# Routed expert stages of a twelve-stage kernel: results scattered to the tokens' order instead of gathered

**Trace summary.** How to read it: one execution, slowest core, us unless ns; L and a number is a source line. 1 busy time by engine, 2 the same in 40 slices (tenths; PEclk the granted TensorE clock), 3 DMA queues, 4 the chain that set the end, 5 groups by cost and what they waited for, 6 DMA issues and landing times.

```text
span 3777.5 us, 55703 instructions
## 1 busy us (share of the span) xinstructions
PE 3004.9 (80%) x19168; PEld 1903.0 (50%) x19168; DVE 2153.2 (57%) x5908; ACT 1531.0 (41%) x3837; POOL 267.6 (7%) x416
## 2 busy tenths in 40 slices
PE   4599998559978879998989963925566398999699
PEld 4444444546746734435756743913466244544344
DVE  1277776129748746757758752446423555566445
ACT  2366666135735624554645721201111122355222
POOL 2100000110000000000000003030022000011000
PEclk9899999779989988998999986966778699899699
DMA  4300000150100100001100113720054053000054
GB/s 134 114 1 1 1 1 1 64 162 9 38 28 7 33 17 1 1 1 36 25 23 19 38 59 95 204 74 3 36 172 143 18 119 96 1 1 1 4 118 107
DMA packets 98566, 189.52 MB, mean 50 GB/s; under 512 B 14976, under 2 KB 61184, under 8 KB 93696
## 3 DMA queue, kind: packets, MB, share of 16 engines
q1 hardware_dynamic: 89824, 168.76, 16.0%
q0 software_dynamic: 7424, 16.86, 1.4%
q10 hardware_dynamic: 1056, 0.52, 0.1%
HBM read 148.53 MB, written 20.53 MB: 45 GB/s over the span
## 4 chain that ended last, share of the span: by engine, by line
PE 66%; DVE 15%; POOL 5%; DMA 4%; issue 4%; ACT 3%; DVEq 3%; SPq 0%; POOLq 0%; ACTq 0%
PE ps L1589 6%; PE ps L937 5%; PE ps L1332 4%; PE ps L951 3%; PE ps L658 3%; PE ps L965 3%; PE ps L1600 3%; PE ps L633 3%; PE ps L645 3%; PE ps L2163 3%; PE ps L2231 2%; POOL slots_in L333 2%; POOL arena L339 2%; PE ps L2186 2%; DMA arena<-in_l_w 2%
## 5 line engine op out<-in xcount | busy, mean ns | idle before, releaser
L951 PE MATMUL ps<-arena 32*128 32x512 f32 (+3 forms) x1024 | 328.4, 581 | 9.9 <-ACT arena L1069 9.6
L937 PE MATMUL ps<-arena 32*128 32x512 f32 (+3 forms) x1024 | 327.4, 592 | 10.0 <-DVE arena L1120 4.9
L1069 ACT ACTIVATE arena<-ps 128x512 f32<-128x512 f32 (+3 forms) x384 | 198.9, 549 | 271.3 <-DVE ps L1156 139.8
L1589 PE MATMUL ps<-xT,arena 128*128 128x512 f32 x544 | 257.8, 598 | 1.4 <-ACT arena L233 1.4
L2138 PEld LDWEIGHTS ps<-ident,arena 128*128 128x128 f32 x1536 | 185.6, 200 | 80.0 <-DVE arena L2416 76.1
L2138 PE MATMUL ps<-ident,arena 128*128 128x128 f32 x1536 | 197.3, 287 | 34.9 <-DVE arena L2416 31.1
L764 DVE TENSOR_REDUCE arena<-ps 128x2 f32<-128x1024 f32 x128 | 156.6, 1223 | 114.6 <-PE ps L633 110.2
L2304 ACT ACTIVATE arena<-arena 128x128 f32<-128x128 f32 x512 | 198.2, 390 | 3.6 <-DVE arena L2432 3.4
L937 PEld LDWEIGHTS ps<-arena 32*128 32x128 f32 x1024 | 146.4, 197 | 105.5 <-DVE arena L1123 60.3
L2128 PE MATMUL ps<-arena,xT 128*128 128x512 f32 x384 | 185.1, 624 | 9.6 <-DMA arena<-in_lf_scales 7.5
L1622 ACT ACTIVATE arena<-ps 128x512 f32<-128x512 f32 x136 | 81.2, 597 | 264.3 <-PE ps L1589 264.3
(11 more groups left out here) (302 smaller groups left out, 6235.8 us busy)
## 6 DMA issues: line engine op xcount, KB each, us to landing
arena<-in_l_w SPq DMA_DIRECT2D x80, 512.0 KB, 4.3
arena<-gates_dram SPq DMA_DIRECT2D x64, 512.0 KB, 6.5
arena<-in_l_w SPq DMA_DIRECT2D x48, 514.0 KB, 4.7
arena<-arena SPq DMA_DIRECT2D x128, 128.0 KB, 2.4
arena<-slots_in SPq DMA_DIRECT2D x32, 256.0 KB, 2.9
arena<-in_l_w SPq DMA_DIRECT2D x34, 192.0 KB, 2.4
slots_out<-arena SPq DMA_DIRECT2D x20, 260.0 KB, 5.5
slots_in<-arena POOLq DMA_DIRECT2D x16, 256.0 KB, 11.1
```

The lines of the kernel that those rows point to most:

```text
L937: pe.matmul(k.ps[:, MAX_BANKS[mm % len(MAX_BANKS)], 0:cols], b["q"][group(j), g, bt * SEQ + t * P:bt * SEQ + (t + 1) * P], b["k"][group(j) ...
L951: o = pe.matmul(k.ps[:, bank, first:SEQ], b["k"][group(j), g, bt * SEQ + t * P:bt * SEQ + (t + 1) * P], b["q2"][group(j), it % 2, first:SE ...
L1069: a.activation(to[:, first:SEQ], k.ps[:, bank, first:SEQ], ACT.Exp).then_inc(k.sem("fa_exp"), 1)
L1589: o = pe.matmul(k.ps[:, 4 + 2 * (step % 2) + half, :], weights(step)[:, half * P:(half + 1) * P], k.xT[:, g * GROUP:(g + 1) * GROUP], star ...
```

**Timings so far.**

- time, median of 3 runs: 3770.1 us (3768.15 to 3774.14)
- the profiled execution: its own time: 3779.29 us
- the profiled execution: its span: 3777.5 us
- granted TensorE clock over the span: 0.883 of full speed
- busy share: PE, DVE, ACT, POOL: 80%, 57%, 41%, 7%
- chain that ended last, by engine: PE 66%, DVE 15%, POOL 5%, DMA 4%, issue 4%, ACT 3%
- on it, POOL at line 333 (scatters), at line 339 (gathers): 2%, 2%

**Computes.**

```python
def _L0_ffn_ref(hidden_states, gate_w, w1, b1, w2, b2):          # ffn0, x = x + 0.5 * this
    gate_probs = jax.nn.softmax(x @ gate_w.T, axis=-1)
    expert_idx = jnp.argmax(gate_probs, axis=-1)
    expert_w = jnp.take_along_axis(gate_probs, expert_idx[:, None], axis=1)[:, 0]
    for e in range(n_experts):
        ye = jax.nn.relu(x @ w1[e] + b1[e]) @ w2[e] + b2[e]
        out = out + jnp.where((expert_idx == e)[:, None], ye * expert_w[:, None], 0.0)

def _L2_ffn_ref(s, W_in, in_norm_w, Wr, expert_bias, Wg, Wu, Wd, enorm_w, out_norm_w, W_out):   # ffn2
    h = rmsnorm(x @ W_in.T, in_norm_w)
    logits = h @ Wr.T
    _, idx = jax.lax.top_k(logits + expert_bias, 2)
    gates = jnp.zeros_like(logits).at[jnp.arange(N)[:, None], idx].set(softmax(sel))
    for e in range(Wg.shape[0]):
        oe = rmsnorm((silu(h @ Wg[e].T) * (h @ Wu[e].T)) @ Wd[e].T, enorm_w[e])
        out = out + gates[:, e:e + 1] * oe
    return rmsnorm(out, out_norm_w) @ W_out.T
```

**Change tried.** In both routed kinds the store to `slots_out` and the gathers go. Instead each slot learns its token's place: GpSimd first fills `slot_homes` in DRAM with places that belong to nobody, then scatters to it one 4-byte place per token and pick (16 or 32 indirect DMA of 128 values), and loads the list back into `home`. These come behind the scatters of the token rows on the same engine. For each finished tile GpSimd then scatters the 128 result rows straight to `tokens_out`, in the order of the tokens (24 or 40 indirect DMA); rows of unused slots go to places past the tokens. When all are sent, SyncE loads the results back with plain DMA, one for each quarter of the tokens and each pick (4 in ffn0, 8 in ffn2), and VectorE takes each quarter as it lands. A table `rt_homes` (72 columns) is loaded at the start of the stage, and VectorE has three more small operations behind its placing.

```diff
--- before.py
+++ after.py
@@ -241,6 +241,8 @@
 ROUTE_TILES = {1: 24, 2: 40}
 ROUTE_WAYS = 2
 WEIGHT_WAYS = 4
+SENT = (1, 2)
+NOBODY = 2 * TOKENS
 
 
 def route_layout(k, b, picks):
@@ -264,6 +266,12 @@
     b["ended"] = a.take(tiles, 8)[0:1]
     b["expert"] = a.take(tiles)[0:1]
     b["expert_i"] = a.take(tiles).bitcast(mybir.dt.int32)[0:1]
+    if picks in SENT:
+        b["homes"] = a.take(2 * TILES + 40).bitcast(mybir.dt.uint32)
+        b["low"] = a.take(picks, TILES).bitcast(mybir.dt.uint32)
+        b["high"] = a.take(picks, TILES).bitcast(mybir.dt.uint32)
+        b["spot"] = a.take(picks, TILES).bitcast(mybir.dt.uint32)
+        b["home"] = a.take(tiles).bitcast(mybir.dt.uint32)
     b["zero"] = a.take(4, P)
     b["slots"] = a.take(tiles, P)
     b["slotsT"] = a.take(2, GROUP)
@@ -271,6 +279,8 @@
 
 def route_loads(k, sp, m, b):
     ready = k.sem("loaded")
+    if "homes" in b:
+        sp.dma_start(b["homes"], k.ins["rt_homes"]).then_inc(ready, 16)
     sp.dma_start(b["tables"], k.ins["rt_tables"].partition_broadcast(P)).then_inc(ready, 16)
     sp.dma_start(b["before"], k.ins["before"]).then_inc(ready, 16)
 
@@ -306,11 +316,18 @@
             sp.wait_ge(k.sem("ex_down"), r["tiles"] + j - WEIGHT_WAYS + 1)
             load(j)
         g, rest = divmod(j - 9, TPG)
-        if rest or g < 0:
+        if rest or g < 0 or picks in SENT:
             continue
         sp.wait_ge(k.sem("ex_out"), r["tiles"] + (g + 1) * TPG)
         sp.dma_start(k.slots_out[width][g * GROUP:(g + 1) * GROUP, :].rearrange("(a p) d -> p a d", p=P),
                      b["out"][:, g * TPG:(g + 1) * TPG, :]).then_inc(k.sem("rt_stored"), 16)
+    if picks in SENT:
+        sp.wait_ge(k.sem("rt_sent"), 16 * (r["sent"] + tiles))
+        come = k.tokens_out[width][0:picks * TOKENS, :].rearrange("(q t p) d -> p q t d", q=picks, p=P)
+        for g in range(GROUPS):
+            some = slice(g * TPG, (g + 1) * TPG)
+            for q in range(picks):
+                sp.dma_start(b["back"][:, q, some, :], come[:, q, some, :]).then_inc(k.sem(f"rt_back{g}"), 16)
 
 
 def route_pool(k, po, m, b, picks, src, back, width):
@@ -326,6 +343,11 @@
         for g in range(tiles // TPG):
             po.dma_start(k.slots_in[g * GROUP:(g + 1) * GROUP, :].rearrange("(a p) d -> p a d", p=P), b["zero"])\
                 .then_inc(k.sem("rt_zeroed"), 16)
+    if picks in SENT:
+        spots = k.slot_homes[picks]
+        po.wait_ge(k.sem("loaded"), k.loaded[m])
+        po.dma_start(spots.rearrange("(p j) a -> p (j a)", p=P), b["homes"][:, 2 * TILES:2 * TILES + tiles])\
+            .then_inc(k.sem("rt_nobody"), 16)
     po.wait_ge(k.sem("rt_zeroed"), 16 * r["zeroed"])
     po.wait_ge(k.sem("rt_places"), r["calls"] + 1)
     for t in range(TILES):
@@ -333,12 +355,33 @@
             po.indirect_dma_start(k.slots_in[0:tiles * P, :],
                                   bass.IndirectOffsetOnAxis(ap=b["dest_i"][:, q, t:t + 1], axis=0),
                                   src[:, t, :], None).then_inc(k.sem("rt_scattered"), 16)
-    po.wait_ge(k.sem("rt_stored"), 16 * (r["groups"] + tiles // TPG))
+    if picks in SENT:
+        route_send_pool(k, po, m, b, picks, width)
+        return
+    po.wait_ge(k.sem("rt_stored"), 16 * (r["stored"] + tiles // TPG))
     for t in range(TILES):
         for q in range(picks):
             po.indirect_dma_start(back[:, q, t, :], None, k.slots_out[width][0:tiles * P, :],
                                   bass.IndirectOffsetOnAxis(ap=b["dest_i"][:, q, t:t + 1], axis=0))\
                 .then_inc(k.sem(f"rt_gathered{2 * t // TILES}"), 16)
+
+
+def route_send_pool(k, po, m, b, picks, width):
+
+    r, tiles, spots = k.routed[m], ROUTE_TILES[picks], k.slot_homes[picks]
+    po.wait_ge(k.sem("rt_nobody"), 16 * (r["asked"] + 1))
+    po.wait_ge(k.sem("rt_spots"), r["asked"] + 1)
+    for t in range(TILES):
+        for q in range(picks):
+            po.indirect_dma_start(spots, bass.IndirectOffsetOnAxis(ap=b["spot"][:, q, t:t + 1], axis=0),
+                                  b["homes"][:, q * TILES + t:q * TILES + t + 1], None).then_inc(k.sem("rt_told"), 16)
+    po.wait_ge(k.sem("rt_told"), 16 * (r["told"] + picks * TILES))
+    po.dma_start(b["home"], spots.rearrange("(p j) a -> p (j a)", p=P)).then_inc(k.sem("rt_home"), 16)
+    po.wait_ge(k.sem("rt_home"), 16 * (r["asked"] + 1))
+    for j in range(tiles):
+        po.wait_ge(k.sem("ex_out"), r["tiles"] + j + 1)
+        po.indirect_dma_start(k.tokens_out[width][:, :], bass.IndirectOffsetOnAxis(ap=b["home"][:, j:j + 1], axis=0),
+                              b["out"][:, j, :], None).then_inc(k.sem("rt_sent"), 16)
 
 
 def route_places_pe(k, pe, m, b):
@@ -389,6 +432,11 @@
     v.tensor_scalar(b["expert"], b["expert"], 7.0, None, ALU.min)
     v.drain()
     v.tensor_copy(b["expert_i"], b["expert"]).then_inc(k.sem("rt_experts"), 1)
+    if picks in SENT:
+        v.tensor_scalar(b["low"], b["dest_i"], P - 1, None, ALU.bitwise_and)
+        v.tensor_scalar(b["high"], b["dest_i"], 7, None, ALU.logical_shift_right)
+        v.drain()
+        v.scalar_tensor_tensor(b["spot"], b["low"], float(tiles), b["high"], ALU.mult, ALU.add).then_inc(k.sem("rt_spots"), 1)
 
 
 def route_experts(k, eng, m, b, picks):
@@ -547,8 +595,8 @@
             .then_inc(k.sem("ex_out"), 1)
     v.drain()
     for t in range(TILES):
-        if t % (TILES // 2) == 0:
-            v.wait_ge(k.sem(f"rt_gathered{2 * t // TILES}"), 16 * (r["rows"] + TILES) // 2)
+        if t % TPG == 0:
+            v.wait_ge(k.sem(f"rt_back{t // TPG}"), 16 * (r["back"] + 1))
         o = v.scalar_tensor_tensor(k.x[:, t, :], b["back"][:, 0, t, :], b["sum"][:, t:t + 1], k.x[:, t, :], ALU.mult, ALU.add)
     o.then_inc(k.sem("x_updated"), 1)
 
@@ -1451,8 +1499,7 @@
     back, mean, root = b["back"], b["mean"], b["root"]
     for q in range(GROUPS):
         some = slice(q * TPG, (q + 1) * TPG)
-        if q % 2 == 0:
-            v.wait_ge(k.sem(f"rt_gathered{q // 2}"), 16 * (k.routed[m]["rows"] // 2 + TILES))
+        v.wait_ge(k.sem(f"rt_back{q}"), 16 * (k.routed[m]["back"] + 2))
         v.tensor_tensor(mean[:, :, some], back[:, :, some, P], back[:, :, some, P], ALU.mult)
         v.drain()
         v.scalar_tensor_tensor(mean[:, :, some], mean[:, :, some], F32_EPS, back[:, :, some, P + 1], ALU.add, ALU.add)\
@@ -1487,6 +1534,9 @@
     down = i["L2_ffn_Wd"].transpose(0, 2, 1).reshape(E2, C2, P, DIM).transpose(0, 2, 1, 3).reshape(E2, P, C2 * DIM)
     a["l2_w"] = c(_np.concatenate([i["L2_ffn_Wg"].transpose(0, 2, 1), i["L2_ffn_Wu"].transpose(0, 2, 1)], axis=2))
     a["l2_w_down"] = c(down.transpose(1, 0, 2))
+    own = _np.arange(P)[:, None]
+    a["rt_homes"] = c(_np.concatenate([P * _np.arange(2 * TILES)[None, :] + own, NOBODY + P * _np.arange(40)[None, :] + own],
+                                      axis=1).astype(_np.uint32))
     a["rt_tables"] = c(_np.concatenate([P * _np.arange(TILES), _np.tril(_np.ones((8, 8))).reshape(-1), _np.arange(40)]).astype(f))
 
 
@@ -2539,10 +2589,10 @@
     a["lf_move"] = c(_np.stack([down, carry], axis=1))
     a["lf_cos"], a["lf_sin"] = table(cos, 1.0), table(sin, -1.0)
 
-relu_moe = {"weights": 16 * ROUTE_TILES[1] // WEIGHT_WAYS, "loads": 5, "exps": 1, "norms": 1, "transposes": 1, "gates": 1, "stores": 0, "backs": 0, "picks": 1, "sync": relu_moe_sync, "tensor": relu_moe_pe,
+relu_moe = {"weights": 16 * ROUTE_TILES[1] // WEIGHT_WAYS, "loads": 6, "exps": 1, "norms": 1, "transposes": 1, "gates": 1, "stores": 0, "backs": 0, "picks": 1, "sync": relu_moe_sync, "tensor": relu_moe_pe,
             "scalar": relu_moe_act, "vector": relu_moe_dve, "pool": relu_moe_pool}
 
-swiglu_moe = {"weights": 16 * SLOTS2 // WEIGHT_WAYS, "loads": 7, "exps": 1, "norms": 3, "transposes": 3, "gates": 1, "stores": 0, "backs": 0, "picks": 2, "sync": swiglu_sync,
+swiglu_moe = {"weights": 16 * SLOTS2 // WEIGHT_WAYS, "loads": 8, "exps": 1, "norms": 3, "transposes": 3, "gates": 1, "stores": 0, "backs": 0, "picks": 2, "sync": swiglu_sync,
               "tensor": swiglu_pe, "scalar": swiglu_act, "vector": swiglu_dve, "pool": swiglu_pool}
 small_moe = {"weights": 16 * E3 // 4, "loads": 4, "exps": 1, "norms": 1, "transposes": 1, "gates": 1, "stores": 1, "backs": 1, "sync": small_sync,
              "tensor": small_pe, "scalar": small_act, "vector": small_dve}
@@ -2573,7 +2623,12 @@
         k.loaded, k.exps, k.weights, loads, exps, weights = [], [], [], 0, 0, 0
         k.slots_in = nc.dram_tensor("slots_in", (ROUTE_TILES[2] * P, P), F32, kind="Internal").ap()
         k.slots_out = {w: nc.dram_tensor(f"slots_out{w}", (ROUTE_TILES[2] * P, w), F32, kind="Internal").ap() for w in (P, ROW2)}
-        k.routed, route = [], {"calls": 0, "rows": 0, "groups": 0, "tiles": 0, "staged": (0,) * ROUTE_WAYS, "zeroed": 0}
+        k.tokens_out = {w: nc.dram_tensor(f"tokens_out{w}", (NOBODY + ROUTE_TILES[2] * P, w), F32, kind="Internal").ap()
+                        for w in (P, ROW2)}
```

(12 more changed lines are left out.)

**Outcome.** The edit saved 2.4% of the run time.

The changed kernel takes 3676.14 us (median of 4 runs, 3667.91 to 3685.76) against 3769.12 us before (4 runs, 3759.43 to 3774.14): ratio 0.9757, 95% interval 0.9724 to 0.9791, or 93 us less. The profiled execution took 3685.76 us, over a span of 3683.8 us.

What follows compares the result with a forecast made beforehand. The prediction took the serial tail of each routed stage, in which TensorE idles, as the time to win: 3770 us, less 92 for the tails, plus 17 for 4-byte scatters and longer start, gives 3695 us, between 3676 and 3730.

Steps and rivals of the forecast that it cites:

- the starts: Start of the routed stages, with the change: a longer start was to cost 1 us.
- The step on the tails: Serial tails behind the last tile: 14 us less per ffn0, 32 us per ffn2, 92 us over two calls of each.
- The send: Behind the last tile: one scatter stays, 4.4 us until it has landed, like the token scatter.
- the charge for the lists: 4-byte scatters while the first tiles load weights: 3 to 5 us lost per call, about 16 us in all.
- The 80%: DMA engines while the first tiles load weights: already 80% busy, the ground for the 3 to 5 us lost per call.
- GpSimd would catch up: Under the ffn0 tiles: 16 places and 24 sends at 1.28 us take 52 of the 64 us.
- The strongest way to the other side: Under the tiles: slow 4-byte writes delay places, pile up sends, starve weights; 30 us lost per call, near 3800 us; slower 0.06.

**Why the prediction held, and where its sum was off.**

The forecast was 3695 us, between 3676 and 3730, and faster with a chance of 0.90. The measured 3676.14 us is faster. It stands 0.14 us inside the range, and the four runs behind it spread over 18 us, so that it fell inside and not outside is luck. The direction and the mechanism were right, and the terms of the sum were too careful: in the traces the tails gave 95.6 us instead of 92, the stretches of the tiles lost 2.6 us instead of 16, and the starts gave 0.5 us instead of losing 1. That makes 18.5 of the 18.9 us by which the forecast was too high.

The main cause of the 93 us: before, 16 (ffn0) or 32 (ffn2) gathers stood one after the other behind the last tile, at 1.25 us of GpSimd each, while TensorE idled (0 us busy in the 26.2 us behind the tiles of the first ffn0). After, one scatter of the last tile's results (a send) of some 2.3 us, plain loads and VectorE's combining stand there, and the indirect DMA have moved under the tiles, where GpSimd was idle. The four tails, from VectorE's last tile to the first load of the next stage, shrank by 95.6 us in the traces, the whole span by 93.7. That it is the place of the indirect DMA and not the form of the way back is shown by holding all sends until the last tile: same loads, same waits, and the kernel took 3837.0 us, 63 us more than the kernel before, its tails longer by 157 us than in the changed kernel, which is 124 held sends at 1.26 us.

The step on the tails (92 us less) came out right at 95.6, partly by errors that cancel. In the two ffn0 it was 16 us each instead of 14, in the two ffn2 30 and 34 instead of 32. For an ffn2 the forecast added a send of 4.4 us, a first load of 2.8, seven more loads in series at 1.2 (256 KB at the 244 GB/s that it named is 1.07) and one quarter of VectorE at 3.4: 19 us. Measured from the last tile to the end of the combining: 19.8 us (2428.40 to 2448.24), but made of a send of 2.6 us with its issue, 3.8 us until the first load can be used, and all four quarters of VectorE, 13.45 us. The loads need 10 us in all, about 1 us each after the first; VectorE's 3.4 us per quarter is more than the 2 us of a quarter's two loads, so VectorE, not the loads, sets the end. With VectorE made to wait for all loads, the tails grew by 3 us in an ffn0 and 6.4 to 7 us in an ffn2: that is what the finer waits are worth.

The send was taken as 4.4 us from the row of the last token scatter in ffn0, which ran while 2 MB of weights were being loaded. At the end of a stage the engines are free, and it landed in 2.2 to 2.3 us. The Trainium skill's page "DMA: Bandwidth & Descriptors", section "Anatomy of one DMA — SWDGE (gpsimd) path", fits about 2.0 us plus the bytes at 436 GB/s for such a transfer, which as an estimate gives 2.15 us for 64 KB; the trace's 2.23 us for the last send of the first ffn0 agrees.

The term that was mis-sized most is the charge for the lists, the scatters of 4 bytes by which each slot learns its token's place: 3 to 5 us per call, about 16 us in all. It was read off the busy share of the DMA engines, and off the wrong stretch. The 80% are of 79 to 103 us; the first list of the changed kernel was made from 59.35 to 79.26 us, and from 59 to 79 us the trace before has 62%. Nor was it asked how much of the engines the scatters would take. The trace after gives 1.8% of the 16 engines to GpSimd's queue while the first ffn2 makes its list (1.6 to 3.3% at the start of the tiles of the other three calls), and the four stretches of tiles are 2.6 us longer in sum, which is within the noise: they differ by 3.5 us between the changed kernel and the one in which VectorE waits for all loads, where this code is the same. Three other measurements bear on it. With the gathers replaced by plain loads, and no lists and sends at all, the kernel took 3675.5 us, the same within the intervals (ratios to before 0.9751 and 0.9757, each to about 0.003, which alone would leave room for 17 us), and its tiles 368.4 us against 374.6, 6 us less. With all sends held until the last tile, so that the lists stand under the tiles without them, the tiles took 370.7 us, 1.3 us less than before. With the list made twice in the kernel before, it lost 12 to 24 us over four calls, 6 to 12 us for one list if both cost alike. So the lists are not free: beside a second list the packets of weights and stores took 84% of the engines for 8.40 MB, against 74% for 8.60 MB without it. But beside the first list, made where the changed kernel makes its own, it was 67% against 64%, so one list costs rather less than half of that loss. The cost is below the charge; between nothing and 12 us it stays open. The same page of the Trainium skill, section "Specifications", gives 512 bytes as the least transfer for full rate, with a read-modify-write below it. No run here shows that by itself; at 128 writes of 4 bytes every 1.26 us the trace shows the 1.8%.

That GpSimd would catch up was right: in the first ffn0 it began to send at 87.8 us, with seven tiles finished, and from the fourteenth send, at 104.9 us, it waited for VectorE's tiles. The forecast added up only its 40 scatters, 51 us (not 52) at the 1.28 us that it took from the landing of the last store; from the start of the first gather, 131.36 us, it is 1.26. Between list and sends GpSimd also stood idle for 8 us, until the list had landed (4.7 us) and was loaded back (3.2 us).

The strongest way to the other side, 30 us lost per call by 4-byte writes, did not come about; even two lists cost 3 to 6 us per call.

**To carry to other kernels.**

When a stage ends in a row of serial indirect DMA, count them and multiply by the issuing engine's pitch, the time from one to the next: that is the most that can be gained if the permutation can be done per tile as results come out. Here 96 gathers at 1.25 us make 120 us, of which 96 came back; one send, the loads and VectorE's combining remain. For the cost under the loop, measure what the new traffic itself takes of the engines; the busy share of the old traffic says only how little room there is, and it has to be read from the stretch in which the new traffic will run. Take a transfer's duration from a row in which the engines are as loaded as they will be where it is to stand.

**What the runs showed of the hardware.**

An indirect DMA of 128 rows costs GpSimd about 0.95 us and comes every 1.25 to 1.26 us whether a row has 4, 512 or 520 bytes, scatter or gather: at these sizes what counts is the number of instructions, not the bytes. The scatters stand above with 957 to 960 ns; the gathers of the kernel before are

```profile
L339 POOL DMA_INDIRECT arena<-slots_out,arena x96 | 91.6, 954 | 421.1 <-DMA slots_out<-arena 393.1 <-issue 28.0
```

The landing of a scatter of 128 rows of 512 or 520 bytes took 2.27 us with idle DMA engines and 4.44 us beside 2 MB of weights, as these two rows of the changed kernel show, the last token scatter of the first ffn0 and the last send of the first ffn2:

```profile
58.09 4.44 DMA slots_in<-xn,arena
...
2428.73 2.27 DMA tokens_out<-arena
```

The token scatter is the last of 16 in a row, but that is not what makes it slow: with all sends held, the last of 40 in a row landed in 2.33 us.
